# Small operations of a 15-entry leaf problem moved from VectorE to ScalarE and GpSimd, and three of them to a later place in the step

## What was changed

Ln and den are computed by ScalarE (Ln after `x_term` in the first step, den right after the root); c2, the flag `far` (formerly f, now 1 - nf) and X1 by GpSimd, which also makes 2 d_l and d_l². The test of the entry is rewritten: |2 d_l dlt + d_l²| in one ScalarE operation, compared as dd·EPS² < e2, instead of three ScalarE operations and dd < e2·EPS⁻². In the schedule rc2, Lk and X2 move into the first step of the next sweep, rE, dlt and Lmax into the second step.

```diff
-SCHEDULE = (("Lk X2", "S", "rS", "A1", "Ln dp", "", "", "c", "cL c2", "Lmax e2", "t3 rE", "dlt"),
-            ("", "", "", "", "den", "", "", "rden", "ns", "o", "nf f o2", "thr X1 rc2"))
-LATE = ("Lk", "X2")
+SCHEDULE = (("", "rc2", "Lk", "X2", "S", "rS A1", "", "dp", "c", "", "cL", "e2 t3"),
+            ("", "rE", "dlt", "", "Lmax", "", "", "rden", "ns", "o", "nf", "o2 thr"))
+LATE = ("rc2", "Lk", "X2")
...
                 elif name == "cL":
-                    after("c", "Ln")
+                    after("c")
+                    dve.wait_ge(s_ln, s + 1)
                     did("cL", TT(cL, c_, Ln, ALU.mult))
...
                 elif name == "t3":
-                    after("cL", "c2")
+                    after("cL")
+                    dve.wait_ge(s_lc2, s + 1)
                     did("t3", dot2(q2_, t3, cL, c2))
...
-                elif name == "den":
-                    dve.wait_ge(s_lr, s + 1)
-                    did("den", STT(out=den, in0=root, scalar=sd, in1=dlt, op0=ALU.mult, op1=ALU.add))
                 elif name == "rden":
-                    after("den")
+                    dve.wait_ge(s_lden, s + 1)
                     did("rden", dve.reciprocal(rden, den))
...
                 elif name == "nf":
                     dve.wait_ge(s_ld, s + 1)
-                    did("nf", TT(nf, dd, e2s, ALU.is_lt))
-                elif name == "f":
-                    dve.wait_ge(s_ld, s + 1)
-                    did("f", TT(f, dd, e2s, ALU.is_ge))
+                    did("nf", STT(out=nf, in0=dd, scalar=EPS ** 2, in1=e2, op0=ALU.mult, op1=ALU.is_lt))
+                    nf_done[s] = lc.n
...
-                elif name == "X1":
-                    after("f")
-                    did("X1", TT(X1, c2, wide(f), ALU.mult))
...
                 elif name == "X2":
-                    after("rc2", "X1", "nf")
+                    after("rc2", "nf")
+                    dve.wait_ge(s_lx, s + 1)
                     did("X2", STT(out=X2, in0=rc2, scalar=nf, in1=X1, op0=ALU.mult, op1=ALU.add))
...
+            def leaf_normal(s):
+                act.wait_ge(s_leaf, rS_done[s])
+                act.activation(lf[:, 48:48 + LEAF], REC[:, s + 1, 16:16 + LEAF], ACT.Copy, scale=rS).then_inc(s_ln, 1)
...
                 act.activation(root, dlt, ACT.Sqrt, scale=dlt, bias=e2).then_inc(s_lr, 1)
+                act.wait_ge(s_lr, s + 1)
+                act.activation(den, root, ACT.Identity, scale=sd, bias=dlt).then_inc(s_lden, 1)
 
             def leaf_entries(s):
-                act.wait_ge(s_lb, 2 * s + 1)
-                act.activation(d_m, dlt, ACT.Identity, scale=2.0, bias=d_l).then_inc(s_lm, 1)
-                act.activation(e2s, e2, ACT.Copy, scale=EPS ** -2)
-                act.wait_ge(s_lm, s + 1)
-                act.activation(dd, d_m, ACT.Abs, scale=d_l).then_inc(s_ld, 1)
+                act.wait_ge(s_le, 2 * s + 2)
+                act.activation(dd, dlt, ACT.Abs, scale=d_2, bias=d_sq).then_inc(s_ld, 1)
...
-                if turned:
-                    leaf_sign(s)
                 if k >= 1:
                     x_term(k - 1)
-                if turned:
+                if 0 <= s < SWEEPS and half_ == 0:
+                    leaf_normal(s)
+                if 0 <= s < SWEEPS and half_ == 1:
+                    leaf_sign(s)
                     leaf_root(s)
                     leaf_entries(s)
...
+            def near_part(s):
+                far = RW[:, 0, s:s + 1]
+                pool.wait_ge(s_leaf, nf_done[s])
+                pool.tensor_scalar(far, nF[:, s:s + 1], -1.0, 1.0, ALU.mult, ALU.add).then_inc(s_lf, 1)
+                pool.wait_ge(s_lf, s + 1)
+                pool.tensor_tensor(X1, c2, far.broadcast_to([1, LEAF]), ALU.mult).then_inc(s_lx, 1)
...
                 m = N - 1 - k
+                if 0 <= k - 2 - LEAF_AT < 2 * SWEEPS and (k - LEAF_AT) % 2 == 0:
+                    near_part((k - 2 - LEAF_AT) // 2)
                 if k >= 1:
                     update(k - 1)
...
+                    pool.tensor_tensor(d_l, dp, base, ALU.add).then_inc(s_lb, 1)
+                    pool.wait_ge(s_leaf, c_done[s])
+                    pool.tensor_tensor(c2, c_, c_, ALU.mult).then_inc(s_lc2, 1)
+                    pool.wait_ge(s_lb, 2 * s + 1)
+                    pool.tensor_tensor(d_2, d_l, d_l, ALU.add).then_inc(s_le, 1)
+                    pool.tensor_tensor(d_sq, d_l, d_l, ALU.mult).then_inc(s_le, 1)
```

More of the change, by code:

```diff
@@ L283, in gnn_block @@
         s_leaf = sem("leaf_step")
-        s_lm = sem("leaf_entry_before_last_ready")
+        s_lden = sem("leaf_denominator_ready")
+        s_ln = sem("leaf_normalised")
+        s_lc2 = sem("leaf_squares_ready")
+        s_le = sem("leaf_entry_factors_ready")
+        s_lf = sem("leaf_far_ready")
+        s_lx = sem("leaf_near_part_ready")
         s_ld = sem("leaf_entries_multiplied")
@@ L350, in column @@
             return v.rearrange("(n o) -> n o", o=1)
-        t3_done = {}
+        rS_done, c_done, t3_done, nf_done = {}, {}, {}, {}
         @block.sync
@@ L682, in twisted @@
                 ch.link(STT(out=lam, in0=bi[:, 12:13], scalar=t1, in1=lam, op0=ALU.mult, op1=ALU.add))
-            (S, Lmax, base, A1_, rS, dp, e2, t3, rE, d_l, dlt, sd, d_m, dd, root, den, rden, ns, lmin, e2s) = (
+            (S, Lmax, base, A1_, rS, dp, e2, t3, rE, d_l, dlt, sd, d_2, dd, root, den, rden, ns, lmin, d_sq) = (
                 lf[:, 400 + i:401 + i] for i in range(20))
@@ L716, in leaf_step @@
             def leaf_step(name, s):
-                nf, f, thr = nF[:, s:s + 1], RW[:, 0, s:s + 1], RW[:, 1, s:s + 1]
+                nf, thr = nF[:, s:s + 1], RW[:, 1, s:s + 1]
                 o, o_was, L = o_(s), o_(s - 1), L_(s)
@@ L726, in leaf_step @@
                     did("rS", dve.reciprocal(rS, S))
+                    rS_done[s] = lc.n
                 elif name == "A1":
@@ L732, in leaf_step @@
                     did("Lmax", dve.tensor_reduce(Lmax, L, AX, ALU.max))
-                elif name == "Ln":
-                    after("rS")
-                    did("Ln", TT(Ln, L, wide(rS), ALU.mult))
                 elif name == "dp":
@@ L741, in leaf_step @@
                     did("c", TT(c_, o_was, wide(dp), ALU.subtract))
+                    c_done[s] = lc.n
                 elif name == "cL":
-                    after("c", "Ln")
+                    after("c")
+                    dve.wait_ge(s_ln, s + 1)
                     did("cL", TT(cL, c_, Ln, ALU.mult))
-                elif name == "c2":
-                    after("c")
-                    did("c2", TT(c2, c_, c_, ALU.mult))
                 elif name == "e2":
@@ L1377, in scalar @@
                 return lf[:, 400 + i:401 + i]
-            dp, e2, t3, d_l, dlt, sd, d_m, dd, root, e2s = (scalar(i) for i in (5, 6, 7, 9, 10, 11, 12, 13, 14, 19))
+            rS, e2, t3, dlt, sd, d_2, dd, root, den, d_sq = (scalar(i) for i in (4, 6, 7, 10, 11, 12, 13, 14, 15, 19))
+            def leaf_normal(s):
+                act.wait_ge(s_leaf, rS_done[s])
+                act.activation(lf[:, 48:48 + LEAF], REC[:, s + 1, 16:16 + LEAF], ACT.Copy, scale=rS).then_inc(s_ln, 1)
             def leaf_sign(s):
@@ L1405, in _ @@
                 s, half_ = divmod(k - LEAF_AT, 2)
-                turned = 0 <= s < SWEEPS and half_ == 1
                 if k >= 1:
                     p_term(k - 1)
-                if turned:
-                    leaf_sign(s)
                 if k >= 1:
                     x_term(k - 1)
-                if turned:
+                if 0 <= s < SWEEPS and half_ == 0:
+                    leaf_normal(s)
+                if 0 <= s < SWEEPS and half_ == 1:
+                    leaf_sign(s)
                     leaf_root(s)
@@ L1609, in update @@
                 pool.tensor_tensor(A1[r, r], A1[r, r], RXS[r, par, r], ALU.subtract).then_inc(s_A, 1)
+            base, dp, d_l, d_2, ns, d_sq = (lf[:, 400 + i:401 + i] for i in (2, 5, 9, 12, 17, 19))
+            c_, c2, X1 = (lf[:, 48 + 16 * i:48 + 16 * i + LEAF] for i in (1, 3, 6))
+            def near_part(s):
[4 more added lines that the diff above has]
+                pool.tensor_tensor(X1, c2, far.broadcast_to([1, LEAF]), ALU.mult).then_inc(s_lx, 1)
             x_factor(0)
@@ L1628, in _ @@
                     pool.wait_ge(s_lb, 2 * s)
-                    pool.tensor_tensor(lf[:, 409:410], lf[:, 405:406], lf[:, 402:403], ALU.add).then_inc(s_lb, 1)
+                    pool.tensor_tensor(d_l, dp, base, ALU.add).then_inc(s_lb, 1)
[4 more added lines that the diff above has]
+                    pool.tensor_tensor(d_sq, d_l, d_l, ALU.mult).then_inc(s_le, 1)
                 if 0 <= s < SWEEPS and half_ == 1:
@@ L1632, in _ @@
                     pool.wait_ge(s_lb, 2 * s + 1)
-                    pool.tensor_tensor(lf[:, 402:403], lf[:, 402:403], lf[:, 417:418], ALU.subtract).then_inc(s_lb, 1)
+                    pool.tensor_tensor(base, base, ns, ALU.subtract).then_inc(s_lb, 1)
             update(STEPS - 1)
```

## The program it belongs to

```python
def _layernorm(x, axis=-1, eps=1e-05): ...
# adj: 120 x 120
degv = A.sum(axis=0) + A.sum(axis=1) - jnp.diagonal(A)
dinv = degv ** (-0.5)
Ln = dinv[:, None] * (jnp.diag(degv) - A) * dinv[None, :]
_, U = jnp.linalg.eigh(Ln)                       # 120 eigenvectors
h = relu(layernorm(x))                           # 128 x 120 x 512
agg = jnp.einsum('vn,bvd->bnd', U, h)
out = relu(agg @ W1 + b1) @ W2 + b2
...                                              # g, theta, phi convolutions, maxpool, softmax attention
z = w_y + out
x + jnp.einsum('nv,bvd->bnd', U, z) + z
```

## The kernel as it stood

| | us |
|---|---|
| median of 3 runs (lowest, highest) | 754.54 (754.12, 755.65) |
| profiled execution, its own time | 754.09 |
| span of its slowest core | 752.3 |
| VectorE busy in the span | 681.5 (91%) |
| VectorE / ScalarE / GpSimd busy, 200 to 300 us | 98.53 / 39.06 / 58.93 |
| ScalarE in the leaf: Sign, root, two of Identity, Copy (each, median) | 0.293, 0.370, 0.278, 0.185 |
| VectorE: den, mean | 0.209 |
| GpSimd: one 1x1 leaf operation, median | 0.195 |
| leaf operations in the trace, first to last rden | 101.0 to 380.0 |

### Profiler output for the unedited kernel

How to read it: one execution, slowest core, us unless ns; L and a number is a source line. 1 busy time by engine, 2 the same in 40 slices (tenths; PEclk the granted TensorE clock), 3 DMA queues, 4 the chain that set the end, 5 groups by cost and what they waited for, 6 DMA issues and landing times.

```text
span 752.3 us, 14224 instructions; the slowest of 8 cores (750.0 to 752.3 us)
## 1 busy us (share of the span) xinstructions
PE 399.5 (53%) x2444; PEld 318.9 (42%) x2444; DVE 681.5 (91%) x4984; ACT 246.1 (33%) x965; POOL 279.9 (37%) x1166
## 2 busy tenths in 40 slices
PE   4991067776655544333236136610001279999996
PEld 3880056665544433222114025500000158777874
DVE  6778999999999999999998999999999758888883
ACT  1220023344433434334322239810000035554452
POOL 2660046656665655555550013310000024344432
PEclk9999999999999999999999999955555579999997
DMA  4000000000000000000000003200000001121211
GB/s 89 1 2 0 0 2 1 2 2 2 1 2 1 2 2 1 2 2 1 2 3 0 14 27 93 80 0 0 1 0 0 0 1 54 53 77 56 53 54 53
DMA packets 9406, 13.88 MB, mean 18 GB/s; under 512 B 2666, under 2 KB 3298, under 8 KB 9315
## 3 DMA queue, kind: packets, MB, share of 16 engines
q1 hardware_dynamic: 9315, 12.97, 6.4%
HBM read 9.03 MB, written 3.93 MB: 17 GB/s over the span
## 4 chain that ended last, share of the span: by engine, by line
DVE 49%; PE 23%; issue 21%; ACT 3%; DMA 2%; POOL 1%; POOLq 0%; DVEq 0%; ACTq 0%; SPq 0%
PE bank L1911 9%; DVE F L904 3%; DVE yv L871 3%; DVE bank L862 2%; DVE bank L892 2%; DVE bank L855 2%; PE bank L1976 2%; DMA xin<-in_x_dram 2%; DVE q L909 2%; DVE lf L693 2%; DVE nw L896 2%; DVE k L918 2%; DVE qg L923 2%; DVE rv L880 1%; DVE Qs L527 1%
## 5 line engine op out<-in xcount | busy, mean ns | idle before, releaser
L1403 ACT ACTIVATE sq<-bank 119x1 f32<-119x1 f32 (+58 forms) x118 | 19.5, 165 | 256.0 <-PE bank L1778 256.0
L1786 PE MATMUL bank<-F,yv 119*119 119x2 f32 (+58 forms) x236 | 42.8, 250 | 103.8 <-DVE yv L871 102.3
L1786 PEld LDWEIGHTS bank<-F,yv 119*119 119x119 f32 (+58 forms) x236 | 32.6, 192 | 125.0 <-DVE yv L871 124.9
L1758 PE MATMUL bank<-C,F 118*118 118x118 f32 (+58 forms) x236 | 53.5, 322 | 34.4 <-DVE F L899 32.2
L1697 POOL TENSOR_TENSOR outL<-outA,outH 121x512 fp32r<-121x512 f32 x16 | 20.6, 1289 | 133.4 <-DVE outH L420 133.4
L1597 POOL TENSOR_TENSOR colp<-LQ,RPS 118x1 f32<-118x1 f32 (+58 forms) x117 | 21.8, 187 | 104.3 <-ACT RPS L1365 104.3
L1683 POOL TENSOR_TENSOR prn<-pr,rsum 128x512 f32<-128x512 f32 x32 | 33.2, 1057 | 55.9 <-DVE rsum L1313 55.9
L1766 PE MATMUL bank<-C,F 118*118 118x118 f32 (+58 forms) x236 | 51.4, 313 | 0.0
L1758 PEld LDWEIGHTS bank<-C,F 118*118 118x118 f32 (+58 forms) x236 | 32.2, 190 | 44.4 <-DVE F L899 41.9
L1876 PE MATMUL bank<-C,ev 120*120 120x120 f32 x1 | 0.5, 456 | 83.8 <-DVE bi L969 83.8
L1782 PE MATMUL bank<-F,LQ 119*119 119x1 f32 (+58 forms) x236 | 40.5, 240 | 0.0
(11 more groups left out here) (552 smaller groups left out, 1821.2 us busy)
## 6 DMA issues: line engine op xcount, KB each, us to landing
xin<-in_x_dram SPq DMA_DIRECT2D x16, 240.0 KB, 2.9
xres<-in_x_dram SPq DMA_DIRECT2D x16, 240.0 KB, 3.2
out_dram<-res SPq DMA_DIRECT2D x16, 240.0 KB, 2.5
w_sb<-in_L_gnn_W_dram SPq DMA_DIRECT2D x2, 256.0 KB
C<-consts_dram SPq DMA_DIRECT2D x1, 326.0 KB, 3.7
gwb<-in_L_gnn_g_w_dram SPq DMA_DIRECT2D x1, 60.0 KB
thb<-in_L_gnn_th_w_dram SPq DMA_DIRECT2D x1, 60.0 KB
phb<-in_L_gnn_ph_w_dram SPq DMA_DIRECT2D x1, 60.0 KB
```

Source lines behind the costliest of these rows:

```text
L1758: mm(bank[0][0:n, 0:n], spread(F[0:n, 3 * k + 4:3 * k + 5], n), ident[0:n, 0:n], start=True, stop=True).then_inc(s_row, 1)
L1786: mm(bank[4][0:m, k:k + 129:128], spread(yv[0:m, k:k + 1], m), F[0:m, 3 * k + 2:3 * k + 4], start=True, stop=True).then_inc(s_dy, 1)
```

## Timing with the edit

Run time stayed within half a per cent, down by 0.36%.

The changed kernel takes 751.95 us (median of 6 runs, 751.14 to 752.28) against 754.37 us (753.78 to 755.65): a ratio of 0.9964, 95% interval 0.9951 to 0.9977. It is faster, by 2.4 us, and not by the 14 us forecast. The profiled execution took 752.28 us, its slowest core 750.5 us.

A forecast was written before the change was run, and what follows sets the result against it. VectorE, busy 98.53 of 100 us, was taken to set the pace. Per sweep of 5.68 us, 0.5 us saved in the tail less 0.2 us first-step growth gives 0.3, times 48 14 us off 754.5: 740 us, range 733 to 750.

The forecast's parts named there:

- The direction: Whole kernel: the change makes it faster, chance 0.87; same 0.04, slower 0.09.
- The tail of the second step: VectorE, qg to the next step's first operation, 0.75 us: only o2 and thr stay, 0.5 us saved a sweep.
- The first step: rc2, Lk, X2 go ahead of S; mean, moments and their reads fall behind x: grows by 0.2 us a sweep.
- rden behind den: Second step: root and den in a row on ScalarE end just when rden is due; little new waiting, 0 assumed.
- What five operations fewer are worth: VectorE loses Ln, den, c2, f, X1 per sweep: at 0.08 us each, 0.4 us as an upper estimate.
- GpSimd's late flag and X1 ahead of its update: On GpSimd they delay colp by about 0.2 us, where cols has slack.
- The strongest way to the other side: VectorE waits for ScalarE's den, GpSimd's c2, X1; near part blocks GpSimd: 0.4 us a sweep, 759 us; slower overall 0.09.

## Afterwards

### Why the prediction was wrong

The changed kernel took 751.95 us against 754.37, a gain of 2.4 us; 740 us had been forecast, 14 us less. The direction was right; the size was not. The main cause of the measured outcome is that two effects, both mostly of the new order, nearly cancel: the second reduction step of a sweep became 0.40 us shorter (3.205 to 2.805) and the first 0.36 us longer (2.647 to 3.008), 48 times.

*The tail of the second step.* The forecast was 0.5 us less between qg and the next step's first operation, because X1 leaves that place and rc2, Lk and X2 move behind it. It fell by 0.44 us, from 0.818 to 0.373. This term nearly held.

The forecast's sum was 0.5 us less in this tail and 0.2 us more in the first step, 0.3 us a sweep in all. The runs show 0.445 less in the tail, 0.36 more in the first step and 0.045 more in the rest of the second step, 0.04 less in all. The largest part of what is missing is the first step, 0.16 us a sweep or 7.7 us.

*The first step.* This is the step of the prediction that failed: it put rc2, Lk and X2 ahead of S, the mean and the moments behind x, and priced the whole at 0.2 us, without asking where the sums of the weights, S, rS and A1, would come to stand. They stand between um and nw now, and nw leads to x, whose matmul the next step waits for. Between um and nw 0.35 us became 0.62, and x came 1.816 us after the step's begin instead of 1.427. With those three operations left out the changed kernel took 742.29 us, 9.7 us less; left out of the kernel before, they were worth 3.6 us. At their old places, also ahead of x, each stood between two operations of the main chain that depend on each other, where VectorE for the most part waited anyway. The place is worth the difference of 6 us. With S given early operands, so that it need not wait for X2, the kernel took 748.76 us: a third of the 9.7 us is that wait, the rest is mostly the time that rS and A1 take between dm and nw, 0.285 us there instead of 0.080. The remaining growth, 0.12 us from the step's begin to um, is what rc2, Lk and X2 add there less what the sums no longer take: with the sums left out of both kernels this stretch took 0.948 us in the new order and 0.714 in the old one, 0.23 us more. That rc2, Lk and X2 are the cause of it was read from the timelines and not tried by leaving them out.

*rden behind den.* The prediction counted that root and den on ScalarE end just when rden, the reciprocal of den, is due, "so there should be little new waiting". This term, put at nothing, failed too: rden started 0.288 us after x instead of 0.133. dlt, which the root needs, had moved into the second step, and den was a second ScalarE operation behind the root (each 0.39 us). That wait of 0.155 us a sweep is 7.4 us; 0.114 of it was made up between k2 and qg, where f and o2 no longer stand (0.298 to 0.184). With rden, ns and o issued one place later, so that one operation of the main chain runs while den is made, the kernel took 747.19 us: 4.8 us came back.

*What five operations fewer are worth.* The prediction gave up to 0.4 us a sweep as an upper estimate, from 0.08 us between the starts of two operations, said that some of them stand in gaps, and did not add it to its sum beyond X1's part in the tail. With the moved work alone, in the old order, the kernel took 761.75 us against 754.07: slower by 7.7 us. Without den, um to dm took 0.293 us instead of 0.281; without Ln, um to dp took 0.175 instead of 0.166. Both had filled time in which VectorE waited for itself. The flag did have a price: without f, k2 to qg took 0.223 us instead of 0.298. But X2 then waits for GpSimd's X1, and t3 for its c2: k2 to t3 grew from 0.073 to 0.211 us. The new order hides these waits: X2 starts 0.59 us after X1 has ended and t3 0.31 us after c2 has (medians), instead of 0.10 and 0.15 us; there the moved work is worth 6.2 us (758.14 with the new order and all work on VectorE, 751.95 with both), with the places that were chosen for it: den on VectorE stood directly ahead of x, which came 0.18 us later with it. Neither half paid alone as it was tried: the order alone cost 4.1 us, the moved work alone 7.7 us.

The Trainium skill advises, in VectorE: DVE Perf Modes, section "Rules for kernel authors", for chained operations: "Minimize op *count*, not sems". The runs here do not bear that out for operations that move to another engine: five fewer on VectorE per sweep, in an unchanged order, made the kernel 7.7 us slower, since waits for the other engines came in, and at least two of the five had cost nothing.

*What held.* GpSimd's late flag and X1 ahead of its update were taken to be harmless, since cols has slack. In the changed kernel cols was written 0.55 us before dm, which reads it, started (median of the first steps). The strongest way to the other side, 759 us from new waits for the two engines, is not what the change as a whole did, but it is close to what its moved work did alone.

Still open: what Ln, den, c2, the flag and X1 are each worth one by one in the new order; only all five together were tried. Nor was the kernel tried with both remedies at once, a later rden and other places for S, rS and A1.

### What to carry to other kernels

On an engine that runs in order, an operation costs the time by which it delays the next operation of the chain that sets the pace: in a gap between two dependent operations little or nothing (den and Ln nothing; S, rS and A1 together 3.6 us at their old places, 9.7 at the new ones), ahead of the operation whose result another engine waits for its full time and its own waits. So before work is taken off a busy engine, look for what would start sooner without it; and when operations are reordered, write down the new sequence from the step's begin to its last handed-over result, and count what was put ahead of it, with the waits of the operations that now follow closely on what they read. Work moved to another engine needs its consumer late enough that nothing waits for it: here the move paid only together with a new order.

### What the runs showed of the hardware

- A VectorE that counts as 98.53% busy, as before between 200 and 300 us, need not be short of time: den and Ln could be taken away without dm or dp starting sooner (um to dm 0.293 us without den and 0.281 with it, um to dp 0.175 without Ln and 0.166 with it).
- A dependent operation starts later after some ends than after others. In the changed kernel S starts at 206.36, 0.15 us after X2 ended (206.21), and without the sums dm starts at 203.29, 0.13 us after um ended (203.16); but den on ScalarE starts at 203.63, 0.03 us after the root ended (203.60), as ScalarE's timeline of the changed kernel shows:

```profile
203.21 0.39 ACT L1390 ACTIVATE lf<-lf 1x1 f32<-1x1 f32 x1 [0.38 <-DVE lf L763]
203.63 0.39 ACT L1392 ACTIVATE lf<-lf 1x1 f32<-1x1 f32 x1
```

 Both dm and S are preceded by more than one wait in the program. That alone is not the reason: k2 has two waits ahead of it, too, and in the changed kernel it starts at 207.60, 0.04 us after q2 ended (207.56). The cause stays open.
- X2 lasted 0.322 us on average with the moved work in the old order, where in 46 of 48 sweeps it ran beside GpSimd's update of the matrix, and 0.200 us in the changed kernel, where in 47 of 48 it ran only beside GpSimd's column operations; the cause was not isolated. The Trainium skill says in GPSIMD Engine Reference, section "Specifications", that GpSimd shares its SBUF interfaces with VectorE and contends with VectorE's operations that have two SBUF inputs, as X2 has; no run here shows that this is the reason.
